# Scores of the first attention as two fp32r passes, and the latent rows' normalisation cut into pieces

## The edit

The shared function becomes two. In the full attention each of q and k is split into an fp32r part and the rest, and both parts are stacked on a head's 32 rows; a product of scores is two fp32r matmuls into the same bank in place of one fp32 matmul. ScalarE and GpSimd make the parts, and the maximum is put in as two parts too. q and k are projected three groups ahead instead of two. In the causal attention scores stay fp32. The next batch's normalised rows are turned in group 1 instead of 2, into a buffer that ScalarE copies over later; the latent rows' normalisation is nine pieces over five steps, and the absorbed weight is computed once instead of once per batch.

```diff
+def full_attention(nc, c, loads, w, beside_loads):
...
+    def keep_qk(act, it, hg, done):
+        if done:
+            act.wait_ge(c.qk_parts.s, c.qk_parts.at(it, done))
+        act.wait_ge(A.full.s, A.may_read(it, 2))
+        q, key = A.read("q", hg), A.read("k", hg)
+        nc.scalar.activation(signed[:], q[:], ACT.Identity, scale=plus_minus)
+        nc.scalar.activation(q_low[:], q[:], ACT.Identity, scale=lower)
+        nc.scalar.activation(ka[:, hg, :], key[:], ACT.Identity)
+        nc.scalar.activation(k_up[:], key[:], ACT.Identity, bias=ones_rows, scale=upper).then_inc(A.free.s, 2)
+
+    def mask_qk(act, it, hg):
+        nc.scalar.activation(qb[:, hg, :], signed.bitcast(F32), ACT.Identity, scale=upper)
+        nc.scalar.activation(k_hi[:], ka[:, hg, :].bitcast(F32), ACT.Identity, scale=upper).then_inc(c.qk_masked.s, 1)
+
+    def split_qk(pool, it, hg, k):
+        pool.wait_ge(c.qk_masked.s, c.qk_masked.at(it, k))
+        nc.gpsimd.tensor_tensor(qa[:, hg, :], q_low[:], signed.bitcast(F32), ALU.add)
+        nc.gpsimd.tensor_tensor(kb[:, hg, :], k_up[:], k_hi[:], ALU.subtract).then_inc(c.qk_parts.s, 1)
+
+    def scores(pe, it, hg, qi, j):
...
+        nc.tensor.matmul(bank[:], qa[head_rows[j], hg, mine], ka[head_rows[j], hg, :], start=True, stop=False)
+        nc.tensor.matmul(bank[:], qb[head_rows[j], hg, mine], kb[head_rows[j], hg, :],
+                         start=False, stop=True).then_inc(D.full.s, 1)
...
+    def negate_max(dve, it, hg, ve):
+        dve.wait_ge(D.free.s, D.released(it, "max", hg, NT - 1, MAX_ORDER[-1]))
+        ve.link(nc.vector.tensor_scalar(max_hi[:], mx, -1.0, None, ALU.mult))
+        nc.vector.tensor_copy(slots[:, :, :, DH], max_hi.bitcast(F32))
+        nc.vector.scalar_tensor_tensor(out=slots[:, :, :, DH + 1], in0=mx, scalar=-1.0, in1=max_hi.bitcast(F32),
+                                       op0=ALU.mult, op1=ALU.subtract).then_inc(c.max_ready.s, 1)
...
+            for hg in range(2):
+                keep_qk(act, 0, hg, hg)
+                act.wait_ge(A.free.s, A.released(0, "k", hg))
+                mask_qk(act, 0, hg)
+            keep_qk(act, 0, 2, 2)
...
+                def scores_t(hg, kt, pair):
...
+                        nc.tensor.matmul(bank[:, :], ka[head_rows[j], hg, keys], qa[head_rows[j], hg, :],
+                                         start=True, stop=False)
+                        mm = nc.tensor.matmul(bank[:, :], kb[head_rows[j], hg, keys], qb[head_rows[j], hg, :],
+                                              start=False, stop=True)
...
+                        scores_t(hg, kt, 0)
+                        if kt == 0:
+                            pe.wait_ge(c.qk_parts.s, c.qk_parts.at(it, hg))
+                        scores(pe, it, after, kt, MAX_ORDER[0])
...
+                    qk(pe, it, (hg + 3) % HG)
+                    turn_max(pe, it, after, hg + 1)
...
+                        if kt == 0:
+                            act.wait_ge(A.free.s, A.released(it, "k", (hg + 2) % HG) if hg else A.all_free(it))
+                            mask_qk(act, it, (hg + 2) % HG)
+                    keep_qk(act, it, (hg + 3) % HG, hg + 1)
...
+                    if hg == 1 and kt == 0:
+                        keep_xt(nc, c, dve, it)
...
+                        for step in norm[2 * kt:2 * kt + 2] if hg == 0 else ():
+                            step()
```

The causal attention, and the weights of the latent rows:

```diff
+LATENT_AT = {(1, 1): (0, 1), (1, 2): (1, 2), (1, 3): (2, 4), (2, 0): (4, 6), (2, 1): (6, 9)}
...
+                        if (hg, kt) == (2, 0):
+                            act.wait_ge(D.free.s, D.released(it, "xt", 1))
+                            nc.scalar.activation(flat(c.xt[:]), flat(w.next_xt[:]), ACT.Identity)\
+                                .then_inc(c.xt_moved.s, 1)
...
-                    if hg == 2 and kt == 0:
-                        keep_xt(nc, c, dve, it)
-                    if hg == 2 and kt == 1:
-                        w.norm_latent(dve, it, c.ve)
-                    if hg == 2 and kt == NT - 1:
+                    if (hg, kt) == turn_at:
+                        keep_xt(nc, c, dve, it, w.next_xt)
+                    if (hg, kt) in LATENT_AT:
+                        for step in latent[slice(*LATENT_AT[hg, kt])]:
+                            step()
+                    if (hg, kt) == (2, 2):
                         w.keep_latent(dve, it)
...
-                        if norm:
+                        for step in norm[:2]:
                             norm.pop(0)()
...
-        for name in ("absorbed",):
+        if first:
             pe.wait_ge(D.free.s, D.may_fill(it))
-            bank = D.fill(name)
+            bank = D.fill("absorbed")
...
+        return [take, lambda: moments(nc, c, ve, lambda i: self.ck[:, i, 0:LAT]),
+                lambda: root_guess(nc, c, ve, c.mv[:, 0:NT, 1])] + [lambda: root_step(nc, c, ve)] * 3 + [apply, weigh, shift]
```

More of the change, by code:

```diff
@@ L274, in turn_xn, with keep_xt @@
         mm.then_inc(c.D.full.s, 1)
-def keep_xt(nc, c, dve, it):
+def keep_xt(nc, c, dve, it, to=None):
+    to = c.xt if to is None else to
     for kd in range(KD):
@@ L819, with causal_attention @@
 MAX_ORDER = (3, 2, 0, 1)
-def softmax_attention(nc, c, loads, w, causal, beside_loads=None):
+LATENT_AT = {(1, 1): (0, 1), (1, 2): (1, 2), (1, 3): (2, 4), (2, 0): (4, 6), (2, 1): (6, 9)}
+def causal_attention(nc, c, loads, w):
     loads = first_batch(nc, c, loads)
-    sb = c.carve(c.back, c.n7 if causal else c.n1)
+    sb = c.carve(c.back, c.n7)
     qs = sb("qs", [P, HG, T])
@@ L846, in softmax_attention @@
     max_uses = NT * HJ + 1
-    tiles = range(NT)[::-1] if causal else range(NT)
+    tiles = range(NT)[::-1]
     y_banks = c.banks[2:4]
+    turn_at = (1, 0)
     def qk(pe, it, hg):
@@ L861, in scores @@
     def scores(pe, it, hg, qi, j):
-        n = (qi + 1) * P if causal else T
+        n = (qi + 1) * P
         pe.wait_ge(D.free.s, D.may_fill(it))
@@ L868, in maximum @@
     def maximum(dve, it, hg, qi, j):
-        n = (qi + 1) * P if causal else T
+        n = (qi + 1) * P
         dve.wait_ge(D.full.s, D.may_read(it))
         bank = D.read("max", hg, qi, j)
[L872 to L879, removed]
+        turn = (D.r - 1) % len(D.banks)
+        apart(nc, c, 4 + turn)
+        ins = nc.vector.tensor_tensor_reduce(
+            w.scratch[:, turn, 0:n], bank[:, 0:n], w.mask[:, T - n:T], 1.0, -3e38, ALU.add, ALU.max,
+            mx[:, qi, j:j + 1])
         ins.then_inc(D.free.s, 1)
@@ L899, in softmax_attention @@
     A.open(4)
-    D.open(w.extra_uses + max_uses, whole=False)
-    c.first_step.open(w.links)
+    D.open(w.first_uses + max_uses, whole=False)
+    c.first_step.open(w.first_links)
     c.max_ready.open(1)
-    if causal:
-        c.kt_ready.open(1)
+    c.kt_ready.open(1)
     with nc.Block() as block:
@@ L911, in _ @@
             pe.wait_ge(D.free.s, D.all_free(0))
-            w.project_latent(pe, 0)
+            w.project_latent(pe, 0, first=True)
             w.turn_latent(pe, 0)
@@ L934, in _ @@
             c.first_step.turn(dve, 0)
-            w.norm_latent(dve, 0, c.first_step)
+            for step in w.latent_steps(dve, 0, c.first_step, first=True):
+                step()
             w.keep_latent(dve, 0)
@@ L956, in softmax_attention @@
         k.close(1)
-    if causal:
-        c.kt_ready.close(1)
+    c.kt_ready.close(1)
     c.y_free.base += 1
@@ L963, in softmax_attention @@
     A.open(NT + HG * (2 + NT * HJ))
-    D.open(KD + w.extra_uses + HG * (max_uses + 2))
+    D.open(KD + w.extra_uses + HG * (max_uses + 2), whole=False)
     O.open(HG)
@@ L968, in softmax_attention @@
     c.os_ready.open(HG)
-    if causal:
-        c.sum_ready.open(HG * NT)
-        c.kt_ready.open(1)
+    c.sum_ready.open(HG * NT)
+    c.kt_ready.open(1)
+    c.xt_moved.open(1)
     c.ve.open(LN_LINKS + w.links)
@@ L981, in scores_t @@
                 def scores_t(hg, kt, pair):
[L982 removed]
+                    q0 = kt * P
                     pe.wait_ge(A.free.s, A.may_fill(it, 2))
@@ L990, in values @@
                 def values(hg, kt):
-                    q0 = kt * P if causal else 0
+                    q0 = kt * P
                     if kt == 0:
@@ L1066, in _ @@
                         beside(hg, kt)
+                    if hg == 2:
+                        pe.wait_ge(c.xt_moved.s, c.xt_moved.at(it, 1))
                     qk(pe, it, (hg + 2) % HG)
@@ new lines, in _, with invert, normalise, beside @@
+                    nc.scalar.activation(os_[:, hg, :], bank[:], ACT.Identity).then_inc(O.free.s, 1)
+        @block.vector
+        def _(dve):
+            for it in turns(reads=(D,)):
+                c.ve.turn(dve, it)
+                norm = next_norm(nc, c, it)
+                latent = w.latent_steps(dve, it, c.ve)
+                def invert(hg):
+                    dve.wait_ge(D.full.s, D.may_read(it))
+                    bank = D.read("den", hg)
+                    nc.vector.reciprocal(rd, bank[:, 0:NT * HJ]).then_inc(D.free.s, 1)
```

(134 more changed lines are left out.)

250 lines of the change are left out of this document (231 added, 19 removed).

## What the kernel has to compute

```python
def _L0_attn_a_ref(x, Wq, Wk, Wv, Wo):              # x: 4 x 512 x 256, 16 heads of 16
    q = (x @ Wq.T).reshape(B, T, h, dh).transpose(0, 2, 1, 3)
    ...
    att = jnp.einsum('bhqd,bhkd->bhqk', q, k) / jnp.sqrt(jnp.float32(dh))
    p = jax.nn.softmax(att, axis=-1)
    out = jnp.einsum('bhqk,bhkd->bhqd', p, v)
    ...
    return out @ Wo.T

def _reference_tuple_inner(x, W_q, Wd_kv, W_uv, W_uk, W_o, gamma, beta):
    absorbed_k = (W_q @ W_uk).reshape(H, DH, L)
    c_kv = _layernorm(jnp.einsum('bsd,ld->bsl', x, Wd_kv), gamma, beta)
    ...
    tmp = jnp.einsum('bshd,hdl->bhsl', q, absorbed_k)
    scores = jnp.einsum('bhsl,btl->bhst', tmp, c_kv) / np.sqrt(DH)
    ...                                             # causal mask, softmax, values, output projection

x = x + _L0_attn_a_ref(_layernorm(x, axis=-1), ...)
...
x = x + _L1_attn_b_ref(_layernorm(x, axis=-1), ...)
```

## The kernel as it stood

| | |
|---|---|
| median of three runs | 2799.8 us |
| profiled execution | 2802.95 us, span 2801.0 us |
| mean granted TensorE clock | 0.915 of full |
| first attention, 60 to 435 us: TensorE / VectorE / ScalarE busy | 367.4 / 215.2 / 159.1 us of 375, clock 1.00 |
| latent attention, 2390 to 2490 us: the same | 89.3 / 60.7 / 34.9 us of 100, clock 0.93 |
| latent attention, 2575 to 2700 us: the same | 108.6 / 76.4 / 40.4 us of 125, clock 0.90 |

### Its profile

One profiled execution on the slowest core, in us unless ns is written; L12 is line 12 of the kernel. 1 busy time (PEld: TensorE's weight loads), 2 busy tenths in 40 slices (PEclk: granted clock), 3 DMA queues, 4 the chain that ended last, 5 costly groups with the idle time before them and its releaser, 6 DMA issues. The chain is left out here.

```text
span 2801.0 us, 38586 instructions
## 1 busy us (share of the span) xinstructions
PE 2429.1 (87%) x13880; PEld 1670.3 (60%) x13880; DVE 1451.3 (52%) x4299; ACT 753.4 (27%) x1295; POOL 696.3 (25%) x891
## 2 busy tenths in 40 slices
PE   7999995795999999759589999999999756888985
PEld 3444444573656565547467888888888643544554
DVE  4565565336555647543454333333334665566656
ACT  2444443340101011224222222222222111233320
POOL 0000004333544435343221212222222101222210
PEclk8999996897999999859789999999999767999997
DMA  5930004323000000052310000000000000000000
GB/s 176 332 100 1 1 1 159 114 78 122 1 1 1 0 1 0 32 186 87 107 56 16 4 14 16 16 1 16 16 1 1 27 1 0 1 1 1 1 1 30
DMA packets 70471, 120.28 MB, mean 43 GB/s; under 512 B 4688, under 2 KB 61520, under 8 KB 68240
## 3 DMA queue, kind: packets, MB, share of 16 engines
q1 hardware_dynamic: 63472, 99.15, 11.1%
q0 software_dynamic: 6816, 18.69, 1.8%
HBM read 61.37 MB, written 56.44 MB: 42 GB/s over the span
## 5 line engine op out<-in xcount | busy, mean ns | idle before, releaser
L865 PE MATMUL banks<-back 32*128 32x512 f32 (+3 forms) x1088 | 344.5, 572 | 26.5 <-DVE back L875 25.4
L1729 PE MATMUL banks<-lin_parts 128*128 128x512 f32 x1152 | 307.5, 412 | 18.9 <-DVE lin_parts L1985 15.7
L1102 ACT ACTIVATE back<-banks 128x1024 f32<-128x1024 f32 (+3 forms) x256 | 217.6, 864 | 277.8 <-PE banks L986 277.8
L1920 DVE TENSOR_TENSOR lin_rows<-banks,back 128x512 f32<-128x512 f32 x128 | 88.6, 692 | 390.0 <-PE banks L1742 389.9
L986 PE MATMUL banks<-back 32*128 32x512 f32 (+3 forms) x1024 | 257.9, 553 | 5.1 <-DVE back L897 5.1
L1729 PEld LDWEIGHTS banks<-lin_parts 128*128 128x128 f32 x1152 | 212.9, 194 | 75.9 <-issue 31.6
L865 PEld LDWEIGHTS banks<-back 32*128 32x128 f32 x1088 | 135.1, 190 | 169.4 <-DVE back L875 70.8
L879 DVE TENSOR_REDUCE back<-banks 128x1 f32<-128x512 f32 x272 | 175.4, 686 | 102.4 <-PE banks L865 101.1
L2050 POOL TENSOR_TENSOR lin_rows<-lin_rows,back 128x256 f32<-128x256 f32 x112 | 82.9, 740 | 452.8 <-ACT back L1883 451.3
L1523 POOL TENSOR_TENSOR lin<-lin 128x512 f32<-128x512 f32 x80 | 101.5, 1269 | 240.4 <-DVE lin L1460 240.4
L1336 PE MATMUL banks<-xt,back 128*128 128x512 f32 x320 | 149.0, 610 | 10.3 <-PEq L416 10.3
(11 more groups left out here) (274 smaller groups left out, 4661.1 us busy)
## 6 DMA issues: line engine op xcount, KB each, us to landing
sorted_rows<-empty_tile SPq DMA_DIRECT2D x16, 2064.0 KB, 19.5
moe<-ffn SPq DMA_DIRECT2D x16, 768.0 KB, 5.9
moe<-sorted_rows SPq DMA_DIRECT2D x78, 129.0 KB, 2.1
moe<-results SPq DMA_DIRECT2D x16, 512.0 KB, 5.0
back<-p_raw SPq DMA_DIRECT2D x8, 1024.0 KB, 5.0
lin_late<-p_late SPq DMA_DIRECT2D x2, 2048.0 KB, 9.4
back<-p SPq DMA_DIRECT2D x1, 3600.0 KB, 17.7
back<-p SPq DMA_DIRECT2D x2, 1792.0 KB, 8.4
```

Source lines behind the costliest of these rows:

```text
L865: nc.tensor.matmul(bank[:, 0:n], qs[head_rows[j], hg, qi * P:(qi + 1) * P], ks[head_rows[j], hg, 0:n], start=True, stop=True).then_inc(D.f ...
L1102: nc.scalar.activation(pt[:, (kt % 2) * 2 + pair, :, q0:T], two[:, :, q0:T], ACT.Exp, scale=0.25).then_inc(A.free.s, 2)
L1729: mm = nc.tensor.matmul(bank[:], wp[:, a, m, kd, r * P:(r + 1) * P], xp[:, b, x, kd, :], start=((a, x, kd) == (0, 0, 0)), stop=((a, x, kd) ...
```

## Forecast, written ahead of the run

TensorE was taken as busy nearly throughout the first attention, and as running dry behind VectorE's absence from the maxima in the latent one. 2799.8 - 23 (first attention, net) - 24 (latent) = 2753 us, 2728 to 2780 in 8 of 10 cases.

## On the chip

Run time went down by 1.6%.

The change takes the kernel from 2801.36 us (median of four runs, 2798.45 to 2804.17) to 2757.77 us (2755.75 to 2759.75): ratio 0.9844, 95% interval [0.9827, 0.9861]. That is 43.6 us or 1.6% less; 46.8 us less had been forecast (2799.8 to 2753), within 2728 to 2780.

A forecast was written before the change was run, and what follows sets the result against it.

The forecast's parts named there:

- Products on strips: First attention's score products: 0.86 to about 0.46 us each; with four strips side by side, 3.2 us less TensorE per group.
- What remains of it per group: First attention: VectorE's maxima and the group's end leave groups 1 to 3 near 17.7 us, 2.7 less.
- Cost of making the parts: First attention: the start loses about 5 us to evictions, masks and GpSimd operations; group 0 may lose 1.
- The rival, ScalarE on the path: First attention: four more ScalarE operations per group, 42 us, cancel the shorter products; near 2815 us; slower given 0.08.
- The lower clock for an idler TensorE: Part of the slower case: an idler TensorE gets a lower granted clock, helping bring the kernel near 2815 us; slower 0.08.
- Latent attention: Latent attention: spreading normalisation over five steps removes waits and one of two projections; about 6 us per batch, 24 in all.
- The sum: Whole kernel: net 23 us from the first attention and 24 from the latent one, 2799.8 down to 2753 us.

## Looking back

### Why the prediction held, and where its terms were off

**Main cause.** Most of the 43.6 us, 25.6 by trace, comes from the first attention, because its products of scores take less of TensorE, which sets the pace there: its records filled 20.43 of 20.43 us of a head group before and 17.43 of 17.88 after. Four products on four strips of 32 rows took 1.08 us as fp32 and take 0.68 us as two fp32r passes each. A head group has eight such sets, 3.2 us less by this measure, and its period fell from 20.43 to 17.88 us. With everything else of the change kept and each product one fp32 matmul again, the period was 20.43 us and the kernel took 2796.3 us, against 2757.8. The latent attention brings 14.2 us by trace, and 16 by the medians: with the latent attention put back alone the kernel took 2774.0 us.

**Products on strips (right, for partly wrong sizes).** The forecast took 0.43 us per fp32 record and 0.23 per fp32r record from matmuls of 128 rows, and 3.2 us per group. On the strips a set's two passes follow each other after 0.53 us in fp32 and 0.34 in fp32r: both longer, with nearly the same difference for the pair, so the sum came out. That the strips run side by side is what the eight records in 0.68 us show; one after another, at 0.23 us each, they would take 1.84. The Trainium skill, "TensorE: Matmul & The Clock Gate", Part 3, says that matmuls in distinct row groups of the array overlap. These records agree.

**What remains of it per group (right in size, not in reason).** 2.7 us of the 3.2 were forecast for groups 1 to 3; the last measured 2.54. The reason given was that VectorE's maxima and the group's end would then hold the group. They did not yet: TensorE was busy for 17.43 of the 17.88 us, and VectorE for 12.0. With the second pass left out, groups at full clock took 16.70 us, another 1.2 less, and only there did TensorE wait noticeably (1.9 us without records), mostly for ScalarE. That the size came out at 2.5 is in part luck.

**Cost of making the parts (mis-sized in its parts, right in the net).** Forecast: 5 us at the start, up to 1 us in group 0 of each batch. The maxima of the very first group were added only 2.1 us later than before. The stretches with a batch's end and group 0 cost more, 5.0 us in all four. In the third batch it was 34.3 us against 33.0: the copy of the last output now stands behind four evictions on ScalarE instead of two, so that TensorE waits 1.62 us for it rather than 0.72, and it waits another 1.0 us for VectorE's maxima in group 0 itself; the granted clock is 0.95 over the stretch instead of 1.00. In the second it was 35.9 us at 0.90. With one fp32 matmul per product, where none of the shorter passes' gain stands against it, the parts and the new order cost 14.7 us over the first attention. The net gain, 23 us forecast, was 25.6.

**The rival, ScalarE on the path (it did not happen).** The strongest case for slower let 2.6 us of new evictions per group land on the path. In groups 1 to 3 the period fell all the same: ScalarE rose from 9.9 to 11.9 us busy and had 6 us to spare in 17.9. Where it shows is the batch's end, where TensorE waits 0.9 us longer for ScalarE and the granted clock over that stretch is lower, 0.90 to 0.95 in the last three batches. The lower clock for an idler TensorE, the rival's other half, did come once more was taken away: with the second pass left out the kernel took 2769.4 us. The rival's 2815 us holds 10 us or more for that clock that no row priced.

**Latent attention (right direction, over-sized: this step failed).** The forecast was 6 us per batch, 24 in all, from the end of the waits behind the normalisation and from one projection less. The batches gave 3.1, 4.0, 3.4 and 3.7 us, 14.2. Two things were missing. The work that moved had a price where it went: in the second batch group 0, with two of the next batch's normalisation steps per step, took 1.4 us more and group 1 3.7 more, against the 9.1 that group 2 lost; in the other batches group 0 took 2.0 to 2.9 us more. And in group 1 TensorE mostly ran below the full clock: 20.59 us at a mean granted clock of 0.92 in the second batch, 19.02 at 1.00 in the fourth, with the same work (the clock is the third number from the end):

```profile
2608.86:2627.88 19.02, 18.12 (x144) 9.83 (x146) 13.30 (x71) 7.36 (x13) 5.37 (x17) 1.00 0.00 1
```

The projection that was dropped gives nothing in the new place: with it back in every batch the kernel took 2756.5 us. In the old place it stretched VectorE's absence from the maxima from 7.8 to 9.8 us, and what that was worth is not shown. That cutting the normalisation into pieces matters was right: with all nine back in one step group 2 of the third batch took 27.5 us instead of 21.5, and the kernel 2778.7 us. By trace that is 8.7 us in the batches, by the medians 20.9; what fills the difference is open.

**The sum.** Forecast 23 + 24 = 47, measured 25.6 + 14.2 and 3.8 elsewhere. Part of the closeness is luck: the second term was two thirds too large, 9.8 us, and of these 2.6 came back in the first attention and 3.8 in layers without an edit, where the expert choice met a higher granted clock in the profile after.

### What to carry to other kernels

Where TensorE sets the pace with fp32 products of few rows, splitting the operands and stacking high and low parts on the unused rows can pay even if three other engines must make the parts: here the shorter passes were worth some 40 us and all the making and reordering cost 15. Size such a term by the spacing of records in the shape and row group used, and count work that moves at its new place, not only the gap that it leaves. Taking still more work off TensorE can cost time, through the granted clock, as leaving out the second pass did here; look at that row before cutting further.

### What the runs showed of the hardware

Less work on TensorE made the kernel slower. With the second fp32r pass left out the kernel took 2769.4 us against 2757.8. At full clock its head groups were 1.2 us shorter, but after 4 us with TensorE busy for only 2.27 us (no single wait above 0.80 us) the granted clock fell from 1.00 to 0.50, 1.2 of 2.4 GHz, and stayed there for 16 us although TensorE was then busy all of the time. It rose while TensorE ran the projections of q and k. So it did in two other groups, after some 13 us; in a fourth it was back after some 3.5 us, in the middle of the scores. Groups with one of the long stretches took 21.5 to 23.1 us instead of 16.7. Other groups had the same waits (2.21 us busy of 4) and kept the clock, so the waits alone do not settle it. The Trainium skill, "TensorE: Matmul & The Clock Gate", Part 1, has the same two levels, lays the lower one to an idle TensorE, and tells of a kernel whose clock went back and forth when TensorE idled briefly but often between groups of matmuls. The two levels agree, and short waits stood before the fall here too.

Work added to TensorE cost the kernel nothing in one place. The projection put back into each latent batch, two matmuls of 512 columns in fp32, left the kernel at 2756.5 us; from the second batch on all batches took 85.4 us, where the kernel without it had 85.3, 88.2 and 85.5, the 88.2 at a granted clock of 0.90 and the others at 0.94, against 0.96 with the projection. Head group 1, which holds it, took 20.8 us at full clock with it, and without it 20.6 at a clock of about 0.9 in three batches and 19.0 at full clock in one.
